# A vision tower on one core: the experts and the gate in single fp32 products in place of high and low parts, and list tables partly on GpSimd

## Chip, cores and metric

One core of one Trainium2 chip. The metric is the device time of an execution in microseconds; the median of three executions is 574.4 us (570.15 to 574.75). The engines are TensorE (PE; PEld is its weight load), VectorE (DVE), ScalarE (ACT), GpSimd (POOL) and SyncE (SP), which only issues DMAs. Each runs its own queue in order, and they wait for each other on semaphores.

## The reference, cut to what matters

Four images of 257 tokens of 256 features pass through two layers. The first has patches, attention and a gated feed-forward part; the second has linear attention, and then a mixture of experts, which the change is about:

```python
hs = x @ sw1 + sb1                                   # shared expert: 256 -> 512
shared_out = swiglu(hs) @ sw2 + sb2                  # silu(a) * b, 256 -> 256
probs = softmax(x @ gate_w + gate_b)                 # 8 experts
topk_probs, topk_idx = top_k(probs, 2)
cw = sum(one_hot(topk_idx, 8) * topk_probs[..., None], axis=2)
hr = x @ rw1[e] + rb1[e]                             # for each expert e
out_e = swiglu(hr) @ rw2[e] + rb2[e]
return shared_out + sum over e of out_e * cw[..., e]
```

`x` is the layer-normalised stream, and the result is added to the stream.

## The kernel before, in words

Everything up to the expert tiles is a list of small steps, (kind, image), sorted by hand-set times (`AT`, `timetable`, `walk`); each engine walks the same list and does its part of each step. `V_STEPS` are emptied from PSUM by VectorE, `A_STEPS` by ScalarE; the PSUM tiles `unit` go round in a ring of three, and small ones in a ring of two, so a step also waits until the step three (or two) places before it in its ring has been emptied.

Most products are "exact" in three fp32r products: each operand is split into a high part (a rounding copy) and a low part (the operand minus the high part), and `exact` (L617) multiplies high by high, high by low and low by high. For a weight the split is a step `split`: a DMA into `stage`, a copy on ScalarE (L1021), a subtraction on GpSimd (L1275), and only then the next load into that half of `stage`. Pieces 0 to 5 are the layers' weights (5 is the gate and the output biases `Ebh`, `Ebl`), pieces 6 to 14 the shared expert (`Wsh`, `Wsl`) and the eight experts (pairs in `Wall`), at the times `W2` to `W5` and `E0` to `E8`.

The mixture for image b: `ln` 3 normalises into `xn` (ScalarE, L1041) and SP stores the rows in `token_rows`; `xt` 3 transposes (TensorE, L646) and splits into `XMh` (ScalarE, L1058) and `XMl` (VectorE, L1426); `gl` makes gate logits, `gate` turns them back; `cwT` makes the softmax, the ranks, the choice `mk` and the weights `cw` (VectorE, L1569 to L1597), whose transposes on TensorE (L858) give `cwx`, used with `Ebh` and `Ebl` for the experts' output biases. `rk` counts the chosen before each token (L865 to L871). `eb` makes the tables `EB` (L1623) and `RB` (L1626), and `ls` multiplies them (L879) into lists of which token goes into which slot of which tile; `tot` makes the tile table, `pick` the row numbers `idb` and the slot weights `cws`. Between them stand the steps of the shared expert: `sa` and `sb` are the two halves of its up product, with `es` (silu, L1194) on ScalarE and the split `ehh`, `ehl` (L1367, L1368) on VectorE; `sd` is the down product with the bias rows, added to the stream `X` and stored.

Then come 24 tiles of 128 slots. GpSimd gathers the rows `xs` of a tile from `token_rows` by an indirect DMA (`fetch`, L1311), three tiles ahead; TensorE transposes them (L924), ScalarE and VectorE split them into `xsh` and `xsl`; the up product is a bias product (L937) and six fp32r products of 512 columns (L941, L942, L946), whose expert weights are addressed by a register; silu and gating give `gsl`; two transposes (L955) and a split give `hsh` and `hsl`; the down product is six products of 256 columns (L966, L967, L971); ScalarE copies to `Y`, and GpSimd adds it by an indirect DMA into `tower_out` or `second_sum` (L1331). At the end `second_sum` is folded into the output. Gathers start when `pick` is done, TensorE's tiles when all steps of the list are done.

Of the kernel before, what the change touches and what calls it, by code (L numbers as in the profile page):

```python
# [49 lines left out]
for _name, _n in (("lat", 2 * 128), ("q0", 2 * D), ("k0", D), ("v0", D), ("o0", 4 * D),  # L50
                  ("r", 2 * D), ("fk", 2 * D), ("fv", 2 * D),
                  ("q1", 2 * D), ("k1", 2 * D), ("v1", 2 * D), ("o1", 2 * D),
                  ("eb", D), ("gate", 2 * NE)):
    W_COLS[_name] = (_at, _n)
    _at += _n
# [10 lines left out]

def homes():

    pair, ffn = 2 * EXPERT, 24 * TP + 96 + 2 * NC * D
    first = 2 * EXPERT + 2 * 8 * D  # L70
    end = first + ffn + 36 * TP + 2 * NC * D + 256 + 128
    return [0, first, first + pair, pair] + [end - pair * e for e in (4, 3, 2, 1)]


N_PIECES = 6 + 1 + NE
PIECES = [("lat", "v0"), ("o0", "o0"), ("r", "fv"), ("q1", "k1"), ("v1", "o1"), ("eb", "gate")]
# [4 lines left out]
for _name, _n in (("cos", D), ("sin", D), ("mask", 128), ("rbd", 128), ("ident", 128),  # L81
                  ("mu_r", 2), ("mu_k", 2), ("bq", 2), ("bk", 2), ("tri", TC), ("ones", 128), ("valid", NC),
                  ("ids", B * NC), ("kind", 1), ("expert", 1), ("pad", 1), ("b1", 4)):
# [6 lines left out]
for _name, _n in (("gamma", D), ("bv", D), ("bo", D), ("gate_b", NE), ("before", NE * NE), ("slot", SLOTS),  # L90
# [34 lines left out]

# [5 lines left out]
def timetable():  # L131
# [31 lines left out]
    for b in range(B):  # L163
# [9 lines left out]
        for name, step in (("ln2", ("ln", 2, b)), ("xt2", ("xt", 2, b)), ("q1", ("q1", b)), ("q1", ("k1", b)),  # L173
# [3 lines left out]
                           ("wo1", ("st", 3, b)), ("ln3", ("ln", 3, b)), ("xt3", ("xt", 3, b)),  # L177
# [6 lines left out]
        yield at + AT["sd"], ("sd", b)  # L184
# [5 lines left out]
    for e in range(NE + 1):  # L190
        yield AT[f"E{e}"], ("split", 6 + e)
# [8 lines left out]
V_STEPS = {"tok", "xt", "lat", "p1", "mT", "pv", "wo", "fk", "kv", "v1", "kvm", "z", "o", "wo1", "gate", "cwT",  # L200
           "rk", "ls", "tot", "pick", "sb", "sd"}
A_STEPS = {"q", "k", "v", "p2", "xf", "r", "q1", "k1", "qe", "ke", "kT", "gl", "sa"}
# [4 lines left out]
SMALL = {"lat", "mT", "pv", "gate", "cwT", "rk", "ls", "tot", "pick"}  # L207
# [10 lines left out]
ST_NO = {s: n for n, s in enumerate(s for s in walk() if s[0] in ("tokd", "st"))}  # L218
XT_NO = {s: n for n, s in enumerate(s for s in walk() if s[0] == "xt")}
# [10 lines left out]
def transposed(ln):  # L230

    return ("xf", ln[2]) if ln[1] == 1 else ("xt",) + ln[1:]


def tower(nc, xp, w_tok, rows, cls_rows, consts, weights, experts, biases, zeros, out):
# [55 lines left out]
    n_mid = W_COLS["eb"][0] - mid0  # L291
# [8 lines left out]
    n_f, n_1 = at_q1 - mid0, W_COLS["eb"][0] - at_q1  # L300
# [76 lines left out]
    pair = 2 * EXPERT  # L377
    size_w = size1 + size3
    after_ffn = size1 + 2 * pair
    HOMES = homes()  # L380
    assert 2 * n_f == pair and size1 == pair + 2 * n_1 and HOMES[1:3] == [size1, size1 + pair]
    assert HOMES[4] >= after_ffn + 552 and HOMES[7] + pair == size_w
    g4 = ExitStack()
    sb(g4, "room_p", [128, 2 * pair])
    esl = sb(g4, "esl", [128, 2, D])
    gsl = sb(g4, "gsl", [128, 2, D])
    sb(g4, "room_q", [128, after_ffn - 2 * pair - 4 * D])
# [7 lines left out]
    gr = sb(g4, "gr", [TC, 8])  # L395
    g4.close()
    gm, gs, gr = (x[:, 0:NC] for x in (gm, gs, gr))
    Wall = sb(ctx, "Wall", [128, size_w], F32R)

    def home(e, a=0, n=EXPERT):  # L400
        return Wall[:, HOMES[e] + a:HOMES[e] + a + n]

    We = [(sb(ctx, "Wsh", [128, EXPERT], F32R)[:, :], sb(ctx, "Wsl", [128, EXPERT], F32R)[:, :])]
    We += [(home(e), home(e, EXPERT)) for e in range(NE)]
    n_eb = W_TOTAL - W_COLS["eb"][0]
    Ebh = sb(ctx, "Ebh", [128, n_eb], F32R)
    Ebl = sb(ctx, "Ebl", [128, n_eb], F32R)
    XMh = sb(ctx, "XMh", [128, 3, 2, TP], F32R)
    XMl = sb(ctx, "XMl", [128, 3, 2, TP], F32R)
# [12 lines left out]
    cw = sb(ctx, "cw", [TC, 2, NC, NE])  # L422
# [6 lines left out]
    RB = sb(ctx, "RB", [TC, 2 * NC, SLOTS])  # L429
# [28 lines left out]
    def sem(name):  # L458
# [24 lines left out]
    ge_ok, cw_ok = sem("gate_exp"), sem("expert_weights")  # L483
    dve_step = sem("vector_step")
    h_ok, mk_ok, run_ok, eb_ok, tab_ok, bias_ok = (sem("hidden_ready"), sem("chosen"), sem("chosen_so_far"),
                                                   sem("places_ready"), sem("tile_table"), sem("bias_rows_split"))
    tx_full, tx_hi, tx_lo = sem("slots_transposed"), sem("slots_high"), sem("slots_low")
    one_ok, up_full, es_ok, g_ok = sem("expert_row"), sem("up_full"), sem("silu_ready"), sem("gated")
    th_full, th_hi, th_lo = sem("gated_transposed"), sem("gated_high"), sem("gated_low")
# [35 lines left out]
    def _(sp):  # L525
# [45 lines left out]
        for step in walk():  # L571
# [1265 lines left out]
```

## Time and profile before

| | |
|---|---|
| profiled execution | 571.76 us, span 570.0 us, mean granted clock of TensorE 0.806 |
| median of three runs | 574.4 us |
| TensorE busy | 425.8 us (75%), 2628 matmul instructions |
| VectorE / ScalarE / GpSimd busy | 309.4 / 236.0 / 200.5 us |
| `pick` on TensorE, first expert transpose | 460.31 us, 468.72 us |
| last copy of a tile's result, end of span | 552.16 us, 570.0 us |

Times in rows count from the span's start. A row of the timeline gives start, duration, engine, line of the kernel, operation, tile written and tiles read, shapes, and in brackets the idle time of the engine before it and what ended that.

### The profile page before, as it was taken

To read this page: it belongs to the slowest core of one execution; us is meant where nothing else is said; L and a number is where in the kernel's file an instruction comes from. 1 tells how busy PE (TensorE), PEld (TensorE's weight loads), DVE (VectorE), ACT (ScalarE), POOL (GpSimd) and SP (SyncE) were. 2 spreads that over 40 slices of the span, in tenths; PEclk is the share of its full clock that TensorE was granted. 3 is DMA by queue.
4 is the path that set the end of the run, shared out by engine and by line. 5 is a ranking of instruction groups with operands and counts; after the bars stand their busy time and mean duration, and the time that the engine had idled before them with its cause. 6 is when DMAs were issued, how large, how long until landed. Compare 5 with 4: busy or idle time off the path is not lost.

```text
span 570.0 us, 7716 instructions
## 1 busy us (share of the span) xinstructions
PE 425.8 (75%) x2628; PEld 330.0 (58%) x2628; DVE 309.4 (54%) x694; ACT 236.0 (41%) x483; POOL 200.5 (35%) x270
## 2 busy tenths in 40 slices
PE   4266478989798889785779998855574729999970
PEld 2155265557456447563779977745574717777750
DVE  5832757545655675646642746788545833444420
ACT  0222236456445566475377485325122002433430
POOL 9731502113213321312241044125022423778751
PEclk9877679559669686977869999779766767999995
DMA  8427512332203410000010012021221010554545
GB/s 219 118 85 140 176 48 76 59 57 77 58 12 58 96 57 1 2 0 1 1 57 2 1 56 87 7 74 48 96 85 55 20 46 28 80 89 75 84 55 84
DMA packets 17099, 35.20 MB, mean 62 GB/s; under 512 B 2116, under 2 KB 13044, under 8 KB 16236
## 3 DMA queue, kind: packets, MB, share of 16 engines
q1 hardware_dynamic: 12182, 27.36, 18.0%
q0 software_dynamic: 4880, 7.35, 7.9%
q8 instruction: 22, 0.36, 0.3%
q14 instruction: 15, 0.12, 0.1%
HBM read 25.00 MB, written 11.86 MB: 65 GB/s over the span
## 4 chain that ended last, share of the span: by engine, by line
PE 51%; DVE 22%; ACT 8%; issue 6%; POOL 6%; DMA 4%; POOLq 0%; DVEq 0%; ACTq 0%
PE unit L619 7%; PE unit L620 6%; PE unit L621 6%; PE unit L750 5%; PE unit L723 4%; PE unit L740 3%; ACT xn L1041 3%; DMA xs<-token_rows,idb 3%; DVE st L1359 2%; PE unit L941 2%; DVE mx L1439 2%; PE unit L946 2%; PE unit L942 2%; DVE ehh L1367 2%; PE unit L937 2%
## 5 line engine op out<-in xcount | busy, mean ns | idle before, releaser
L1439 DVE TENSOR_REDUCE mx<-unit 86x2 f32<-86x514 f32 x96 | 63.7, 685 | 35.3 <-PE unit L723 34.7
L1131 ACT ACTIVATE P<-unit 86x516 f32<-86x516 f32 x96 | 55.2, 588 | 30.7 <-PE unit L740 30.6
L723 PE MATMUL unit<-Kst,Qst 128*86 128x258 f32 x192 | 53.9, 380 | 12.3 <-DVE mx L1439 5.3
L740 PE MATMUL unit<-Qst,Kst 128*86 128x258 f32 x192 | 50.8, 357 | 11.9 <-DVE mx L1439 7.5
L723 PEld LDWEIGHTS unit<-Kst,Qst 128*86 128x86 f32 x192 | 30.4, 202 | 40.4 <-ACT P L1131 15.5
L740 PEld LDWEIGHTS unit<-Qst,Kst 128*86 128x86 f32 x192 | 31.8, 199 | 22.7 <-DVE mx L1439 12.7
L1275 POOL TENSOR_TENSOR Wall<-stage,Wall 128x1536 fp32r<-128x1536 f32 x8 | 27.8, 3481 | 42.2 <-ACT Wall L1021 42.0
L750 PE MATMUL unit<-P,Vt 86*32 86x258 f32 (+1 forms) x384 | 40.7, 507 | 2.4 <-DVE of L1461 1.8
L1289 POOL TENSOR_TENSOR dre<-den,rec 128x258 f32<-128x258 f32 x16 | 12.0, 752 | 80.8 <-ACT rec L1077 80.8
L1259 POOL TENSOR_TENSOR nwt<-rst 86x3 f32<-86x3 f32 x20 | 3.9, 197 | 100.1 <-ACT rst L1027 100.0
L1025 ACT ACTIVATE lnv<-mv,eps 86x3 f32<-86x3 f32 x20 | 5.9, 296 | 76.9 <-DVE mv L1362 76.9
L646 PE MATMUL unit<-cst,xn 86*128 86x86 f32 x96 | 12.9, 285 | 27.9 <-ACT xn L1041 24.0
L1311 POOL DMA_INDIRECT xs<-token_rows,idb x24 | 23.8, 993 | 26.4 <-DVE idb L1678 13.8
L1716 DVE SCALAR_TENSOR_TENSOR gsl<-unit,cws,esl 128x256 f32<-128x256 f32 x24 | 11.6, 483 | 36.6 <-ACT esl L1214 36.6
L646 PEld LDWEIGHTS unit<-cst,xn 86*128 86x128 f32 x96 | 10.5, 171 | 31.1 <-ACT xn L1041 20.6
L1214 ACT ACTIVATE esl<-unit 128x256 f32<-128x256 f32 x24 | 9.2, 385 | 41.5 <-PE unit L946 41.5
L1041 ACT ACTIVATE xn<-X,mrs,rstd 86x256 f32<-86x256 f32 x48 | 25.1, 593 | 2.2 <-issue 1.7
L681 PE MATMUL unit<-wts,xps 112*86 112x256 f32 x72 | 19.3, 430 | 9.0 <-DMA xps<-patches 9.0
L1293 POOL TENSOR_TENSOR ql<-qf,qh 128x516 fp32r<-128x516 f32 x8 | 10.3, 1285 | 43.1 <-ACT qh L1120 43.1
L1331 POOL DMA_INDIRECT tower_out<-Y,idb x12 | 19.0, 1582 | 12.1 <-ACT Y L1227 10.6
L941 PE MATMUL unit<-Wall,xsh 128*128 x48 | 22.6, 470 | 0.0
L858 PE MATMUL unit<-cst,cw 86*8 86x86 f32 x12 | 2.2, 311 | 27.1 <-DVE cw L1583 27.1
(302 smaller groups left out, 1294.3 us busy)
## 6 DMA issues: line engine op xcount, KB each, us to landing
stage<-experts SPq DMA_DIRECT2D x9, 768.0 KB, 4.5
qk_scratch<-qh SPq DMA_DIRECT2D x8, 258.0 KB, 2.6
qk_scratch<-ql SPq DMA_DIRECT2D x8, 258.0 KB, 2.7
Qst<-qk_scratch SPq DMA_DIRECT2D x8, 258.0 KB
Kst<-qk_scratch SPq DMA_DIRECT2D x8, 258.0 KB
stage<-weights SPq DMA_DIRECT2D x3, 512.0 KB, 3.5
xps<-patches SPq DMA_DIRECT2D x4, 338.6 KB, 11.4
second_sum<-zeros SPq DMA_DIRECT2D x1, 1160.0 KB, 5.9
```

The lines of the kernel that those rows point to most:

```text
L619: pe.matmul(dst, lh, rh, start=first, stop=False)
L620: pe.matmul(dst, lh, rl, start=False, stop=False)
L621: return pe.matmul(dst, ll, rh, start=False, stop=last)
L723: ins = pe.matmul(u[0:TC, j, 0:TP], Qst[i % 3][:, h, tok(n // 4)], Kst[i % 3][:, h, :], start=True, stop=True)
L740: ins = pe.matmul(u[0:TC, j, 0:TP], Kst[i % 3][:, h, tok(t)], Qst[i % 3][:, h, :], start=True, stop=True)
L750: ins = pe.matmul(u[32 * j:32 * j + 32, 0, 0:TP], Vt[b % 2][0:kn, t, 8 * (i % 2) + 4 * g + j, :], P[0:kn, g, 4 * t + j, :], start=t == 0, ...
L941: pe.matmul(dst, xsh[:, t % 2, c], wh, start=False, stop=False)
L1041: ins = act.activation(xn[:, b % 2, t, :], X[:, b, t, :], ACT.Identity, bias=mrs[:, n, t:t + 1], scale=rstd[:, n, t:t + 1])
L1131: act.activation(P[:, g, k:k + 2, :], u[0:TC, :, 0:TP], ACT.Exp, scale=HD ** -0.5).then_inc(a_free, 1)
L1275: pool.tensor_tensor(lo, stage[:, p % 2, 0:n], hi[:, 0:n].bitcast(F32), ALU.subtract).then_inc(w_lo, 1)
L1311: pool.indirect_dma_start(xs[:, t % 3], None, xrows, bass.IndirectOffsetOnAxis(ap=idb[:, t:t + 1], axis=0)).then_inc(s_xs[t % 3], 16)
L1439: dve.tensor_reduce(mx[:, i % 2, n // 4, a:a + 2], u[0:TC, :, 0:T], AX, ALU.max).then_inc(v_free, 1)
```

## The change

The gate, the shared expert, the experts and the gathered rows are multiplied in single fp32 products, so the splits of these weights, of `XM`, `es`, `xs` and of the gated rows go. Experts are loaded by plain DMAs into `Wall`, three in a step `load` 0 and six in `load` 1 on SP; three experts get space of their own. `xt` 3 becomes `xm`, emptied by ScalarE alone. Piece 5 is now the biases, 1024 columns wide. The output biases of the experts become a product inside each tile, and the slot weight `cws` a scale of ScalarE's copy to `Y`; `cwT` keeps its VectorE part, but loses `cw`, its transposes and `cwx`. In `eb`, the two products that make `EB` run on GpSimd for images 0 to 2 (`places`) and on VectorE for image 3. The shared expert's steps have new times; `sd` of images 2 and 3 stands behind `pick`. After the second `es` ScalarE loads its table set for the exponential. The steps of the list before `split` 5 are the same.

```diff
-    "SH0": 160.0, "SH1": 161.5, "SH2": 165.5, "SH3": 167.5, "sd": 2.1,
-
-    "W2": 72.25, "W3": 74.25, "W4": 85.0, "W5": 128.5, "E0": 146.0, "E1": 148.5, "E2": 154.0, "E3": 160.25,
-    "E4": 161.5, "E5": 163.5, "E6": 166.0, "E7": 168.2, "E8": 170.4,
+    "SH0": 159.9, "SH1": 163.0, "SH2": 165.3, "SH3": 168.3, "SD0": 165.4, "SD1": 168.4, "SD2": 171.2, "SD3": 171.4,
+
+    "W2": 72.25, "W3": 74.25, "W4": 85.0, "W5": 128.5, "L0": 128.6, "L1": 143.6,
...
-A_STEPS = {"q", "k", "v", "p2", "xf", "r", "q1", "k1", "qe", "ke", "kT", "gl", "sa"}
+A_STEPS = {"q", "k", "v", "p2", "xf", "r", "q1", "k1", "qe", "ke", "kT", "xm", "gl", "sa"}
...
+    def places(engine):
+
+        for x in range(2):
+            ins = engine.tensor_tensor(EB[:, x].rearrange("p n (e j) -> p n e j", j=PLACES),
+                                       wi[:, x].rearrange("p k t e -> p (k t) e").unsqueeze(3).broadcast_to([TC, n6, NE, PLACES]),
+                                       oj[:, :, :].unsqueeze(2).broadcast_to([TC, n6, NE, PLACES]), ALU.mult)
+        return ins
...
+            elif kind == "load":
+                if step[1] == 0:
+                    sp.wait_ge(v_free, FREE_NO["wo", B - 1] + 1)
+                else:
+                    sp.wait_ge(stats, ST_NO["st", 2, B - 1] + 1)
+                for e in range(3) if step[1] == 0 else range(3, NE + 1):
+                    sp.dma_start(home(e, 0, EXPERT), experts[e]).then_inc(s_we if e else s_shared, 16)
...
-                    ins = exact(u[0:NE, 0, 0:TP], *w("gate", c), XMh[:, b % 3, c], XMl[:, b % 3, c], c == 0, c == 1)
+                    ins = pe.matmul(u[0:NE, 0, 0:TP], cc("gate")[:, NE * c:NE * c + NE], XM[:, b, c], start=c == 0, stop=c == 1)
...
+                for m in range(2):
+                    for c in range(2):
+                        at = 2 * D * c + 128 * m + (D if kind == "sb" else 0)
+                        ins = pe.matmul(u[:, m, 0:TP], home(0, at, 128), XM[:, b, c], start=c == 0, stop=c == 1)
+                ins.then_inc(a_full if kind == "sa" else v_full, 1)
...
+                    pe.matmul(dst, onr[:, :], bh[:, 3 * D:4 * D], start=True, stop=False)
                     for c in range(2):
-                        a = 4 * D + D * c
-                        ins = exact(dst, ehh[:, b % 2, c, tok(t)], ehl[:, b % 2, c, tok(t)], wh[:, a:a + D], wl[:, a:a + D],
-                                    False, c == 1)
+                        ins = pe.matmul(dst, es[:, b % 2, c, tok(t)], home(0, 4 * D + D * c, D), start=False, stop=c == 1)
...
-            pe.matmul(dst, one[:, t % 2, :], bh[:, :], start=True, stop=False)
-            pe.wait_ge(tx_hi, t + 1)
+            pe.matmul(dst, one[:, t % 4, :], bh[:, 0:2 * D], start=True, stop=False)
+            pe.wait_ge(tx_ok, t + 1)
             for c in range(2):
-                wh, wl = weights_of(at, 2 * D * c, 2 * D)
-                pe.matmul(dst, xsh[:, t % 2, c], wh, start=False, stop=False)
-                pe.matmul(dst, xsh[:, t % 2, c], wl, start=False, stop=False)
-            pe.wait_ge(tx_lo, t + 1)
-            for c in range(2):
-                wh, _ = weights_of(at, 2 * D * c, 2 * D)
-                ins = pe.matmul(dst, xsl[:, t % 2, c], wh, start=False, stop=c == 1)
+                ins = pe.matmul(dst, xst[:, t % 2, c], Wall[:, 2 * D * c:][:, bass.ds(at, 2 * D)], start=False, stop=c == 1)
...
+            pe.matmul(dst, one[:, t % 4, :], bh[:, 2 * D:3 * D], start=True, stop=False)
+            pe.wait_ge(th_ok, t + 1)
             for c in range(2):
-                wh, wl = weights_of(at, 4 * D + D * c, D)
-                pe.matmul(dst, hsh[:, t % 2, c], wh, start=c == 0, stop=False)
-                pe.matmul(dst, hsh[:, t % 2, c], wl, start=False, stop=False)
-            pe.wait_ge(th_lo, t + 1)
-            for c in range(2):
-                wh, _ = weights_of(at, 4 * D + D * c, D)
-                ins = pe.matmul(dst, hsl[:, t % 2, c], wh, start=False, stop=c == 1)
+                ins = pe.matmul(dst, hst[:, t % 2, c], Wall[:, 4 * D + D * c:][:, bass.ds(at, D)], start=False, stop=c == 1)
...
+                if b == 1:
+                    act.preload_act_table_set("natural_log_exp_and_others")
...
-                act.activation(Y[:, n % 3], DN[:, n % 2, 0:D], ACT.Copy).then_inc(y_ok, 1)
+                act.activation(Y[:, n % 3], DN[:, n % 2, 0:D], ACT.Identity, scale=cws[:, n:n + 1]).then_inc(y_ok, 1)
...
+            elif kind == "eb" and step[1] < B - 1:
+                b = step[1]
+                pool.wait_ge(at_ok, b + 1)
+                if b:
+                    pool.wait_ge(v_full, V_NO["ls", b - 1] + 1)
+                places(pool).then_inc(eb_ok, 1)
...
-                link(dve.tensor_copy(cwx[0:NE, b, :], u[0:NE, 0, 0:TP]))
-                dve.tensor_tensor(cwx[64:64 + NE, b, :], u[0:NE, 0, 0:TP], cwx[0:NE, b, :].bitcast(F32),
-                                  ALU.subtract).then_inc(v_free, 1)
...
+                at_done = (dve.tensor_tensor(wi[:, 1], which[:, :, :, :], gp[:, :, :].unsqueeze(1).broadcast_to(b4), ALU.mult))
+                at_done.then_inc(at_ok, 1)
+                dve.wait_ge(at_ok, b + 1)
+                if b == B - 1:
+                    places(dve).then_inc(eb_ok, 1)
...
-                split(ehh[:, b % 2], ehl[:, b % 2], es[:, b % 2], h_ok)
...
-                dve.scalar_tensor_tensor(gsl[:, t % 2], UP[:, t % 2, D:2 * D], cws[:, t:t + 1], esl[:, t % 2],
-                                         ALU.mult, ALU.mult).then_inc(g_ok, 1)
+                dve.tensor_tensor(gsl[:, t % 2], UP[:, t % 2, D:2 * D], esl[:, t % 2], ALU.mult).then_inc(g_ok, 1)
...
+                dve.tensor_copy(hst[:, n % 2].rearrange("p c s -> p (c s)"), TH[:, n % 2, 0:2 * SLOTS]).then_inc(th_ok, 1)
```

## Rows read from the trace of the kernel before

**Rows 1.** Busy time by stage; after POOL: granted clock, DMA share, GB/s.

```profile
326.00:369.00 43.00, 39.54 (x270) 34.34 (x268) 25.79 (x72) 26.27 (x54) 14.98 (x27) 0.92 0.15 50
...
388.00:408.00 20.00, 9.93 (x73) 9.69 (x72) 13.50 (x27) 7.49 (x12) 8.57 (x9) 0.74 0.30 97
408.00:460.30 52.30, 32.65 (x214) 31.54 (x212) 34.25 (x75) 10.95 (x13) 13.74 (x4) 0.74 0.14 46
460.30:468.70 8.40, 0.62 (x4) 0.54 (x5) 0.70 (x4) 0.00 (x0) 3.14 (x3) 0.58 0.29 78
468.70:478.70 10.00, 9.67 (x24) 6.10 (x24) 2.56 (x7) 2.19 (x6) 2.86 (x3) 0.50 0.13 39
478.70:550.00 71.30, 69.90 (x371) 53.46 (x370) 30.98 (x88) 28.77 (x87) 51.08 (x39) 1.00 0.45 71
```

**Rows 2.** Waits, 326 to 470 us: total, times, longest.

```profile
PE unit L858 <- DVE cw L1583: 27.1, 4, 10.1
...
ACT XMh L1058 <- PE unit L646: 20.6, 3, 13.0
```

**Rows 3.** Timeline of TensorE, 369 to 420 us.

```profile
376.49 0.59 PE L858 MATMUL unit<-cst,cw 86*8 86x86 f32 x3 [7.56 <-DVE cw L1583]
...
403.25 0.59 PE L858 MATMUL unit<-cst,cw 86*8 86x86 f32 x3 [10.07 <-DVE cw L1583]
...
408.00 0.61 PE L646 MATMUL unit<-cst,xn 86*128 86x86 f32 x6
```

**Rows 4.** Groups of VectorE, 326 to 470 us: total us, mean ns.

```profile
L1367 DVE CAST ehh<-es 128x516 fp32r<-128x516 f32 x4 | 9.5, 2364 | 0.1
L1368 DVE TENSOR_TENSOR ehl<-es,ehh 128x516 fp32r<-128x516 f32 x4 | 6.0, 1512 | 0.1
L1623 DVE TENSOR_TENSOR EB<-wi,oj 86x432 f32<-86x432 f32 x8 | 4.5, 601 | 0.1
...
L1616 DVE TENSOR_TENSOR oj<-jj,row 86x54 f32<-86x54 f32 x4 | 4.1, 1023 | 0.0
```

**Rows 5.** Timeline of all engines, 352 to 392 us.

```profile
370.73 3.42 POOL L1275 TENSOR_TENSOR Wall<-stage,Wall 128x1536 fp32r<-128x1536 f32 x1
...
371.16 3.02 DVE L1571 TENSOR_TENSOR gp<-ge,gr 86x24 f32<-86x24 f32 x1
```

**Rows 6.** Groups of ScalarE (326 to 470 us) and of GpSimd: total us, mean ns.

```profile
L1021 ACT ACTIVATE Wall<-stage 128x1536 fp32r<-128x1536 f32 x8 | 11.7, 1478 | 0.0
...
L1275 POOL TENSOR_TENSOR Wall<-stage,Wall 128x1536 fp32r<-128x1536 f32 x8 | 27.8, 3481 | 42.2 <-ACT Wall L1021 42.0
```

**Rows 7.** Timeline of TensorE, 326 to 369 us: fp32 products, starts 0.435 us apart.

```profile
331.54 0.60 PE L797 MATMUL unit<-q1s,neg 128*128 128x258 f32 x2
331.97 0.60 PE L796 MATMUL unit<-q1f,rbd 128*128 128x258 f32 x2
332.41 0.60 PE L797 MATMUL unit<-q1s,neg 128*128 128x258 f32 x2
```

**Rows 8.** Timeline of TensorE, one expert tile.

```profile
521.44 0.38 PE L924 MATMUL unit<-cst,xs 128*128 128x128 f32 x2
521.75 0.50 PE L937 MATMUL unit<-bh,one 40*128 40x512 f32 x1
522.18 0.51 PE L941 MATMUL unit<-Wall,xsh 128*128 x1
522.52 0.39 PE L942 MATMUL unit<-Wall,xsh 128*128 x1
522.75 0.39 PE L941 MATMUL unit<-Wall,xsh 128*128 x1
...
524.62 0.38 PE L924 MATMUL unit<-cst,xs 128*128 128x128 f32 x2
```

**Rows 9.** Timeline of GpSimd in the expert tiles.

```profile
522.32 1.59 POOL L1331 DMA_INDIRECT tower_out<-Y,idb  x1 [0.30 <-ACT Y L1227]
...
525.51 1.58 POOL L1331 DMA_INDIRECT second_sum<-Y,idb  x1 [0.30 <-ACT Y L1227]
```

More of the change, by code:

```diff
@@ L64 @@
 N_OUT = B * TP + SLOTS
+N_BIAS = 4 * D
 def homes():
-    pair, ffn = 2 * EXPERT, 24 * TP + 96 + 2 * NC * D
+    ffn = 24 * TP + 96 + 2 * NC * D
     first = 2 * EXPERT + 2 * 8 * D
     end = first + ffn + 36 * TP + 2 * NC * D + 256 + 128
-    return [0, first, first + pair, pair] + [end - pair * e for e in (4, 3, 2, 1)]
-N_PIECES = 6 + 1 + NE
-PIECES = [("lat", "v0"), ("o0", "o0"), ("r", "fv"), ("q1", "k1"), ("v1", "o1"), ("eb", "gate")]
+    return ([end, end + EXPERT, end + 2 * EXPERT, 0, EXPERT]
+            + [first + EXPERT * e for e in range(4)])
+N_PIECES = 6
+PIECES = [("lat", "v0"), ("o0", "o0"), ("r", "fv"), ("q1", "k1"), ("v1", "o1")]
 C_COLS = {}
@@ L189, in timetable @@
         yield AT[f"W{p}"], ("split", p)
-    for e in range(NE + 1):
-        yield AT[f"E{e}"], ("split", 6 + e)
+    for n in range(2):
+        yield AT[f"L{n}"], ("load", n)
 def walk():
@@ L218 @@
 ST_NO = {s: n for n, s in enumerate(s for s in walk() if s[0] in ("tokd", "st"))}
+_walk = list(walk())
+ST_BEFORE_BIAS = sum(s[0] in ("tokd", "st") for s in _walk[:_walk.index(("split", len(PIECES)))])
 XT_NO = {s: n for n, s in enumerate(s for s in walk() if s[0] == "xt")}
@@ L395, in tower, with home @@
     gr = sb(g4, "gr", [TC, 8])
+    RB = sb(g4, "RB", [TC, 2 * NC, SLOTS])
     g4.close()
+    assert gating + 552 + 2 * NC * SLOTS <= size1 + sizeA
     gm, gs, gr = (x[:, 0:NC] for x in (gm, gs, gr))
-    Wall = sb(ctx, "Wall", [128, size_w], F32R)
-    def home(e, a=0, n=EXPERT):
+    Wall = sb(ctx, "Wall", [128, size_w + 3 * EXPERT])
+    def home(e, a, n):
         return Wall[:, HOMES[e] + a:HOMES[e] + a + n]
[L403 to L409, printed above, removed]
+    bh = sb(ctx, "bh", [40, N_BIAS], F32R)
+    onr = sb(ctx, "onr", [40, TC], F32R)
+    XM = sb(ctx, "XM", [128, B, 2, TP])
     es = sb(ctx, "es", [128, 2, 2, TP])
-    ehh = sb(ctx, "ehh", [128, 2, 2, TP], F32R)
-    ehl = sb(ctx, "ehl", [128, 2, 2, TP], F32R)
-    cwx = sb(ctx, "cwx", [128, B, TP], F32R)
     glf = sb(ctx, "glf", [NE, TP])
@@ L629, in w @@
             a -= start
-            width = {"lat": 128, "gate": NE}.get(name, D)
+            width = {"lat": 128}.get(name, D)
             a += c * width
@@ L662, in feature_major @@
             return ins
-        def up(u, at, wh, wl, xh, xl, n):
-            for m in range(2):
-                for c in range(2):
-                    a = 2 * D * c + at + 128 * m
-                    ins = exact(u[:, m, 0:n], wh[:, a:a + 128], wl[:, a:a + 128], xh[:, c], xl[:, c], c == 0, c == 1)
-            return ins
         pe.wait_ge(s_wt, 16)
@@ L925, in turn_rows @@
             ins.then_inc(tx_full, 1)
-        def weights_of(at, a, n):
-            return [Wall[:, part * EXPERT + a:][:, bass.ds(at, n)] for part in range(2)]
         def up_rows(t, at):
@@ L975, in _ @@
         pe.wait_ge(a_free, len(A_NO))
[L976 to L977 removed]
+        pe.wait_ge(s_we, 16 * NE)
+        pe.wait_ge(off_ok, 1)
         turn_rows(0)
@@ L1810, in _layout @@
     const("b1", b1[0].reshape(4, 128).T)
+    const("gate", halves(w["L1_ffn_gate_w"]))
     rows = np.zeros((1, R_TOTAL), f)
```

231 lines of the change are left out of this document (85 added, 146 removed), and 2 rows, old and new, of the table AT.

## The prediction, made before the change was run

> **What bounds the kernel now.** I read first the busy time by stage [rows 1], then the waits of the last 140 us before the expert tiles and their places on TensorE [rows 2, 3], then VectorE's groups and its timeline there [rows 4, 5], and last one expert tile on TensorE and on GpSimd [rows 8, 9]. The change touches one weight piece at 285 us and nothing before it, so the argument starts at 326 us, where the second layer's images meet the gating. From there to 460.3 us it is a chain of short steps in a fixed order: in the third stretch TensorE is busy 9.93 of 20 us, in the fourth 32.65 of 52.3 and VectorE 34.25 [rows 1]. The waits say which link is late. TensorE waits four times, 27.1 us in all, for VectorE's `cw`, and ScalarE waits 20.6 us for transposes that stand behind that wait in TensorE's order [rows 2]. `cw` itself is short; VectorE comes to it late because it is held inside short instructions. `ehh`, `ehl` and `oj` have means of 2364, 1512 and 1023 ns [rows 4], and the timeline shows how: `gp`, 24 elements wide, lasts 3.02 us while GpSimd subtracts the halves of an expert's weights for 3.42 us [rows 5]. A TensorE that stood idle comes back at the lower clock: mean granted clock 0.74 in the third and fourth stretch, 0.50 in the first two expert tiles, 1.00 after them [rows 1] (1.00 is 2.4 GHz, 0.50 is 1.2 GHz). From 478.7 us on TensorE is busy 69.9 of 71.3 us, and GpSimd's issues repeat every 3.19 us against a tile of 3.18 us: both are at their limit [rows 1, 8, 9].
>
> **Prices.** An fp32 product of 258 columns is two matmul instructions and takes 0.435 us [rows 7]; an fp32r product takes 0.23 us for 512 columns [rows 8], so 0.12 for 258. One fp32 product (0.435) stands against three of high and low parts (0.36): TensorE gets more work, 0.075 us for each product of 258 columns. What goes away is on ScalarE, VectorE and GpSimd: a copy of an expert is 1.48 us on ScalarE and its subtraction 3.48 us on GpSimd, nine of each (eight in the rows, the shared expert's pair is alike) [rows 6].
>
> The Trainium skill speaks against the change here: its page "FP8 and Floating Point Precision", section TensorE Precision Notes, gives true fp32 four passes through the array. The trace shows a ratio of 3.6. By four full passes the tile below would be some 0.3 us longer and the sum about 6 us higher, 555 us (an estimate from that page); the row decides.
>
> **Part by part, up to `pick`.** I follow the order of the steps, since each queue runs it in that order.
> Bias piece: ScalarE's copy grows from 272 to 1024 columns, at 1478 ns for 1536 columns [rows 6] about 0.7 us more in front of a normalisation: +0.7. GpSimd's subtraction for it takes the place of a smaller one and two memsets; I cost that at nothing, and it is up to 2 us if VectorE is held by it.
> 326 to 369 us: two weight copies leave ScalarE, the transposes of `cw` leave TensorE, so image 1's transposes no longer wait behind it, and `XMl` leaves VectorE, 0.7 us an image. TensorE is busy 39.5 of 43 us [rows 1], so little more than its 3.5 idle us can come: -4, bounds -2 and -5.
> 369 to 388 us: the wait for `cw` of image 1 was 7.56 us [rows 3], 2.84 of it `gp` held by GpSimd [rows 5]. Now image 2's transposes start as soon as its rows are normalised; what is late next is GpSimd's chain for that normalisation, some 2 us of small instructions. -7, bounds -5 and -8.
> 388 to 408 us: the third wait, 10.07 us, and 4.7 us of the shared expert's last product (403.25 to 408.00), which stood ahead of image 3's transposes [rows 3] and now stands behind them. Late next is image 3's normalisation behind the first `es` on ScalarE. -13, bounds -9 and -15.
> 408 to 460.3 us: four `ehh` and `ehl` go (0.4 and 0.7 us each when not held) and VectorE is held three times less, by some 3 us each [rows 4]; the last two shared results move behind `pick`. What remains on TensorE at the higher clock is 24 products of 258 columns (images 1 to 3, 10.4 us), two down products of nine instructions (2.9 us each), and about 9 us of lists, ranking and gate that stay: 25 us, interleaved with ranking, lists and tile table on VectorE. Walking the order I get 32 us if TensorE stays at 2.4 GHz and 41 us if each idle stretch puts it back to 1.2 GHz for a while, as now [rows 1]. From 52.3 that is -20 or -11; I take -10, since each hop between engines costs a little that I walked at nothing; bounds -6 and -19.
> Lists on GpSimd: for three images two products of 432 elements leave VectorE (601 ns each [rows 4]) and cost GpSimd 0.98 us each, at 3481 ns for 1536 columns [rows 6]. Behind them on GpSimd wait the normalisation chain of a later image and the next list; for them waits `ls`, which stands behind `wo1` or the shared expert on TensorE. That cover gone, they cost 1 us an image. I take nothing.
> Loads: the experts come in two bursts of DMAs on SP, three and six, and no load waits for a subtraction any more. Queued behind the six is the store of image 0's normalised rows, which nobody needs for some 30 us. Nothing.
> Sum: -34 + 0.7, bounds -22 and -47.
>
> **From `pick` on.** Today 8.4 us lie between `pick` and the first expert transpose [rows 1], filled by the first gather. Two shared results now run on TensorE in that gap, 5.8 us at the higher and 11.6 at the lower clock, and an add on VectorE follows: +2, bounds 0 and +5. In return TensorE is not idle before the tiles: the first two, 10 us at 0.50 today [rows 1], take some 7 us at 1.00: -3, bounds -3.5 and +2. The fourth gather waits on GpSimd for the store of the last shared result, and the adds of results queue behind it: +1, bounds 0 and 2.5.
> A tile: today 3.18 us [rows 8], made of 0.31 for two transposes, 0.43 for the bias with the gap behind it, and fp32r products. After: 0.31 + 0.43 + two fp32 products of 512 columns at 0.86 + 0.25 for the other two transposes + 0.12 for the new bias product + two of 256 columns at 0.43 = 3.71 us. The gap of 0.11 after the first product with an address from a register (0.34 against 0.23 [rows 8]) lies under a longer product now; if each of the four such products showed 0.08 us more, a tile would be 4.0 us. Today's 22 tiles at clock 1.00 take 71.3 us, 3.24 each with their waits for gathers [rows 1]; those waits go, since GpSimd needs 3.19 of 3.71 us. 22 x 0.47 = +10, bounds +9 and +16. The scale that moves to ScalarE's copy of the result, and the copies that take the place of VectorE's subtractions, lie beside TensorE. The tail (last adds, fold) stays.
>
> **Sum.** -34 + 0.7 + 2 - 3 + 1 + 10 = -23.3 on the profiled execution's 571.8 us: 548.5 us. That execution lies 2.6 us under the median of the three runs and inside their spread of 4.6; I leave the forecast on it.
>
> **Rivals.** (1) TensorE stays at the higher clock through the whole gating, since its order has fewer waits: -47 before `pick`, about 536 us. For it: 1.00 wherever it is not starved [rows 1]; against it: the last image's ranking, lists and table are serial on VectorE and starve it anyway. (2) VectorE's serial work rules that stretch and the moved steps buy little: -20, some 562 us. For it: VectorE's 34 of 52 us [rows 1]; against it: a third of that is time held. (3) The change doesn't free VectorE, because the list products on GpSimd hold it as the weights did. The rows bear the mechanism out [rows 5]; its price is GpSimd's instruction of about 1 us, twice an image, or four times that if their patterns of four dimensions are slow on GpSimd: +3 to +12, some 556 us. The Trainium skill, page "SBUF — State Buffer", section Who interferes with whom, has the rule: a VectorE instruction with two inputs in SBUF and a GpSimd one that reads SBUF shut each other out for a whole instruction; the trace agrees (`gp`, 3.02 us), and by it `RB` would be held. (4) Slower: the tiles are TensorE's alone now, and if its clock fell to 1.2 GHz in the loop, a tile would be near 7 us and the loop 80 us longer, about 618 us. It decides from a mean tile of 4.75 us, where 22 x 1.51 eats what the rest gains. Against it: the stretch from 478.7 us on is at 1.00 [rows 1], and TensorE will have fewer gaps.
>
> **How the numbers follow.** Forecast 0.58 (541 to 557), rival 1 0.16, rival 2 0.14, rival 3 0.08, rival 4 0.04. 1%, 5.7 us, is about what a measurement of this kernel can tell from no change. The range of 534 to 564 leaves out the far ends of rivals 1 to 3 and all of 4. Faster 0.92; same 0.04 from the ends of rivals 2 and 3; slower 0.04, rival 4.
>
> **What would show it.** Right: no VectorE instruction over 2 us between 326 us and `pick`; no wait for `cw`; `pick` at 420 to 435 us; a tile of 3.7 us at clock 1.00 without waits for gathers; the first tiles already at 1.00. Wrong: a tile under 3.5 or over 4 us, list products over 2 us each on GpSimd, or a new wait of TensorE between 380 us and `pick` (for `es`, for the lists) as long as the one removed.

## The result and the profile after

The changed kernel takes 565.1 us (median of four runs, 559.6 to 565.8) where the kernel before took 573.6 beside it: ratio 0.984, interval 0.980 to 0.988. The forecast was 548.5, its range 534 to 564. The direction was right; about 15 us of the forecast gain of 23 are missing. The profiled execution took 564.75 us with a span of 562.2, 7.8 less than the span before. Ratios compare fast executions only: one of the four executions of the kernel before with 128 rows, the profiled one, was over 1.5% longer than the fastest of them and is not in its ratio.

First the busy time by stage, as in [rows 1]: stretch in us, its length, busy time of TensorE, its weight loads, VectorE, ScalarE, GpSimd with their instructions, granted clock, DMA share, GB/s.

```profile
326.00:369.00 43.00, 38.84 (x282) 34.06 (x281) 28.17 (x79) 25.29 (x57) 12.92 (x32) 0.99 0.32 123
369.00:388.00 19.00, 17.77 (x97) 13.87 (x95) 10.83 (x39) 6.52 (x13) 4.01 (x9) 0.76 0.06 17
385.85:423.81 37.96, 30.91 (x165) 23.38 (x165) 21.34 (x75) 6.29 (x11) 2.62 (x2) 0.89 0.07 21
408.00:424.00 16.00, 12.80 (x61) 9.51 (x62) 9.69 (x32) 0.84 (x2) 0.00 (x0) 0.82 0.05 16
...
436.00:450.00 14.00, 6.59 (x21) 2.96 (x19) 1.68 (x6) 1.89 (x6) 2.83 (x3) 0.87 0.16 48
450.00:456.00 6.00, 6.00 (x15) 2.88 (x15) 1.03 (x3) 1.22 (x4) 0.00 (x0) 0.73 0.08 22
456.00:538.00 82.00, 82.00 (x277) 45.04 (x277) 20.40 (x59) 22.07 (x59) 49.56 (x38) 1.00 0.38 61
```

The third stretch goes from image 3's transposes to `pick`, and the fourth is its end. The gating is no longer starved: between these two steps TensorE is busy 30.91 of 37.96 us, where it was busy 32.65 of 52.3 (408.00 to 460.3 us in [rows 1]). The last stretch is the tiles: TensorE has no gap in it, and GpSimd, which was at its limit before [rows 9], works 49.56 of 82 us. The longest waits of TensorE from 326 to 480 us (engine, line, waited for: us in all, times, longest):

```profile
PE unit L910 <- DMA xs<-token_rows,idb: 6.2, 1, 6.2
PE unit L648 <- ACT xn L1011: 4.1, 2, 3.6
PE unit L873 <- DVE acc L1598: 3.2, 1, 3.2
PE unit L850 <- DVE mk L1552: 3.2, 1, 3.2
```

The wait for `cw`, 27.1 us before [rows 2], is gone, and those behind the first line are short, 3.6 us at most. The long one is the first line: gathered rows. TensorE's timeline shows where it lies:

```profile
435.79 0.44 PE L910 MATMUL unit<-cst,xs 128*128 128x128 f32 x2 [1.04 <-DVE X L1646]
...
442.60 0.38 PE L931 MATMUL unit<-cst,gsl 128*128 128x128 f32 x2
449.19 0.69 PE L910 MATMUL unit<-cst,xs 128*128 128x128 f32 x2 [6.21 <-DMA xs<-token_rows,idb]
...
450.53 3.31 PE L922 MATMUL unit<-Wall,xst 128*128 x4
```

The first expert transposes come at 435.79 us, 32.9 earlier than before. Two tiles run at the higher clock, then TensorE stands still for 6.2 us and the third runs at the lower one: its up products take 3.31 us, in later tiles 1.98. GpSimd's timeline names the cause:

```profile
429.18 0.95 POOL L1283 DMA_INDIRECT xs<-token_rows,idb  x1 [0.30 <-issue]
446.39 0.94 POOL L1283 DMA_INDIRECT xs<-token_rows,idb  x1 [16.26 <-DMA tower_out<-X]
```

The row at 446.39 us is the fourth gather. It waits for the store of the last image's base rows (the stream `X` with its shared result, written to `tower_out`). VectorE has added the last shared result at 434.78 + 0.95 = 435.73 us; its store lands 10.7 us later.

One tile in the steady part, beside [rows 8], also on TensorE:

```profile
501.26 0.50 PE L919 MATMUL unit<-bh,one 40*128 40x512 f32 x1
501.69 1.98 PE L922 MATMUL unit<-Wall,xst 128*128 x4
503.51 0.38 PE L931 MATMUL unit<-cst,gsl 128*128 128x128 f32 x2
503.82 0.38 PE L939 MATMUL unit<-bh,one 40*128 40x256 f32 x1
504.13 1.13 PE L942 MATMUL unit<-Wall,hst 128*128 x4
505.10 0.38 PE L910 MATMUL unit<-cst,xs 128*128 128x128 f32 x2
505.41 0.50 PE L919 MATMUL unit<-bh,one 40*128 40x512 f32 x1
```

Read the distances of the starts, since ends overlap: bias 0.43, up 1.82, transposes 0.31, the new bias 0.31, down 0.97, transposes 0.31, together 4.15 us, where 3.71 was forecast. The spans compare like this (after less before, us):

| from, to | measured | forecast |
|---|---|---|
| start to 326 us (rows before the change's reach, and the bias piece) | +2.2 | +0.7 |
| to the statistics of image 2 (before: 366.80) | -6.0 | -4 |
| to those of image 3 (387.34) | -2.6 | -7 |
| to image 3's transposes (408.00) | -15.8 | -13 |
| to `pick` (460.31; after: 423.81) | -14.3 | -10 |
| `pick` to the first expert transposes | +3.6 | +2 |
| to the third tile's bias product | +4.0 | -2 |
| from there to the last tile's, 21 tiles (68.2; after: 88.6) | +20.4 | +10 |
| to the end of the span | +0.7 | 0 |

Up to the tiles the sum is -32.9 where the forecast had -31.3. What failed lies in the tiles: 6 us in front of the third, 10 in the rest.

### The profile page after: what moved, and what is told of

The parts are those of the page before. It is cut to its first block, busy times and chain, and to the rows that moved or that the text cites. A ratio compares the mean times of both kernels' runs of the same rounds, so it can differ in the third digit from the quotient of the medians.

```text
span 562.2 us, 7171 instructions
## 1 busy us (share of the span) xinstructions
PE 450.6 (80%) x2468; PEld 314.4 (56%) x2468; DVE 267.5 (48%) x638; ACT 219.4 (39%) x450; POOL 176.4 (31%) x266
## 4 chain that ended last, share of the span: by engine, by line
PE 44%; DVE 17%; POOL 12%; issue 10%; ACT 8%; DMA 7%; POOLq 0%; DVEq 0%; ACTq 0%
PE unit L621 6%; PE unit L744 5%; PE unit L623 5%; PE unit L622 5%; PE unit L717 4%; DMA second_sum<-Y,idb 3%; PE unit L734 3%; DVE st L1331 3%; POOL tower_out L1303 3%; PE unit L901 3%; ACT xn L1011 2%; POOL xs L1283 2%; PE unit L888 2%; POOL second_sum L1303 2%; DVE mx L1411 2%
## 5 line engine op out<-in xcount | busy, mean ns | idle before, releaser
L922 PE MATMUL unit<-Wall,xst 128*128 x96 | 48.9, 633 | 0.0
L1664 DVE TENSOR_TENSOR gsl<-unit,esl 128x256 f32<-128x256 f32 x24 | 10.2, 425 | 73.8 <-ACT esl L1186 73.8
L675 PE MATMUL unit<-wts,xps 112*86 112x256 f32 x72 | 21.3, 463 | 9.7 <-DMA xps<-patches 9.7
L942 PE MATMUL unit<-Wall,hst 128*128 x96 | 27.1, 405 | 0.0
L922 PEld LDWEIGHTS unit<-Wall,xst 128*128 128x128 f32 x96 | 16.8, 194 | 18.2 <-issue 18.2
L1303 POOL DMA_INDIRECT second_sum<-Y,idb x12 | 18.9, 1579 | 17.5 <-ACT Y L1192 16.4
```

What stands on the lines that cost most here:

```text
L922: ins = pe.matmul(dst, xst[:, t % 2, c], Wall[:, 2 * D * c:][:, bass.ds(at, 2 * D)], start=False, stop=c == 1)
L1303: pool.indirect_dma_start(second if t % 2 else out, bass.IndirectOffsetOnAxis(ap=idb[:, t:t + 1], axis=0), Y[:, t % 3], None, compute_op=A ...
```

## Experiments

Two theories for the tiles: the late gather costs the first part, and something in each tile that the forecast did not price costs the second. For that something there were two candidates in the rows: the gap behind a bias product (0.43 for 512 columns that take 0.23, [rows 8]) might come from the number of rows, 40 among products of 128, or from the address out of a register and the wait that stand behind it. Gains are given as differences of the ratios to the kernel before, times 572 us; the changed kernel has 0.984 in its first and 0.988 in its second measurement (below), so each gain is a pair.

**The wait for the stores, moved.**
```diff
-        for b in range(1, B):
-            pool.wait_ge(s_base[b], 16)
         for n in range(TILES + 2):
             if n + 3 < TILES:
                 fetch(n + 3)
             t = n - 2
+            if t == 0:
+                for b in range(1, B):
+                    pool.wait_ge(s_base[b], 16)
```


> The changed kernel with one thing moved: GpSimd's wait for the stores of images 1 to 3 stands in front of its first add, not in front of its fourth gather. Theory (the gather stands behind the last store, which lands 10.6 us after it is issued because two stores of 258 KB share the queue at 49 GB/s): the wait of 6.2 us for gathered rows at 443 us goes, the first tiles stay at granted clock 1.00, and the third tile's up products take 2.0 us, not 3.3; time 8 us (6 to 9) below the changed kernel, some 556.5. The tile stays at 4.15 us. Rival (the gather itself is late because the stores fill the DMA engines): the wait moves by 1 to 2 us only, time 563 to 565.

554.4 us, ratio 0.971 (0.966 to 0.976): 8 to 10 us under the changed kernel. In the trace the third tile follows without a wait and at the higher clock:
```profile
441.75 0.49 PE L919 MATMUL unit<-bh,one 40*128 40x512 f32 x1
442.17 1.98 PE L922 MATMUL unit<-Wall,xst 128*128 x4
```
From the first expert transposes to the end of the span it is 118.5 us, 126.4 in the changed kernel. The gather was late for the place of the wait alone; the rival falls.

**Bias products on 128 rows.**
```diff
-    one = sb(g0, "one", [40, 4, SLOTS], F32R)
+    one = sb(g0, "one", [128, 4, SLOTS], F32R)
...
-    bh = sb(ctx, "bh", [40, N_BIAS], F32R)
-    onr = sb(ctx, "onr", [40, TC], F32R)
+    bh = sb(ctx, "bh", [128, N_BIAS], F32R)
+    onr = sb(ctx, "onr", [128, TC], F32R)
...
-    own = sb(ctx, "own", [40, TILES])
+    own = sb(ctx, "own", [128, TILES])
...
+                dve.memset(own[:, :], 0.0)
...
-    biases = np.zeros((40, N_BIAS), f)
+    biases = np.zeros((128, N_BIAS), f)
```


> The changed kernel with the bias products on 128 rows, the added 88 rows zero, where they had 40; nothing else. Theory A (TensorE does not load weights beside a running product when the number of rows changes, so each bias product costs about 0.17 us ahead of it and 0.20 behind it on top of its columns): a tile falls from 4.15 to 3.4 us (0.31 to 0.13 for each pair of transposes, 0.43 to 0.23 and 0.31 to 0.12 for the two bias products), time 16 us lower, some 549. Theory B (the gap behind a bias product comes from the wait that stands there, or from the address out of a register): tile 4.15 us, time 565. GpSimd needs 3.18 us a tile and would not bind in either.

547.7 us, ratio 0.957 (0.951 to 0.962): 16 to 18 us under the changed kernel. (`onr` puts the bias product of the shared results on 128 rows too; those lie ahead of the tiles.) One tile of it:
```profile
500.35 0.48 PE L919 MATMUL unit<-bh,one 128*128 128x512 f32 x1
500.67 1.88 PE L922 MATMUL unit<-Wall,xst 128*128 x4
502.38 0.38 PE L931 MATMUL unit<-cst,gsl 128*128 128x128 f32 x2
502.52 0.36 PE L939 MATMUL unit<-bh,one 128*128 128x256 f32 x1
502.72 1.03 PE L942 MATMUL unit<-Wall,hst 128*128 x4
503.58 0.38 PE L910 MATMUL unit<-cst,xs 128*128 128x128 f32 x2
503.72 0.48 PE L919 MATMUL unit<-bh,one 128*128 128x512 f32 x1
```
The tile takes 3.37 us against 4.15. Each bias product loses 0.17 us in front of it (the transposes take 0.14, not 0.31), 0.11 behind it, and 0.11 in the first expert product after it (1.82 to 1.71, 0.97 to 0.86): 0.39 in all, twice. Theory A has the size right; the last 0.11 it had not named. Its reason, weights that are not loaded beside a running product, no run here shows by itself.

**The address written into the instruction.**
```diff
-                ins = pe.matmul(dst, xst[:, t % 2, c], Wall[:, 2 * D * c:][:, bass.ds(at, 2 * D)], start=False, stop=c == 1)
+                ins = pe.matmul(dst, xst[:, t % 2, c], Wall[:, at + 2 * D * c:at + 2 * D * c + 2 * D], start=False, stop=c == 1)
...
-                at[t] = pe.value_load(tab[0:1, t:t + 1], min_val=0, max_val=max(HOMES))
+                at[t] = HOMES[1 + t % NE]
```


> The changed kernel with the weights' place in the expert tiles written into the instructions, one of the eight homes in turn, where it was a register's value read from the tile table; each tile so takes some expert's weights, not its own expert's. Theory A (an address out of a register costs 0.11 us behind the first product that uses it; four such instructions in a run take 1.82 and 0.97 us, where 1.71 and 0.86 are their columns): the tile falls by 0.22 to 3.93 us, the bias gaps stay at 0.20 and 0.19; time 5 us lower, some 560. Theory B (the register is also what makes the gap behind the bias products): tile 3.55 us, time 551.

562.95 us in one run, and the tile did not move:
```profile
501.02 1.98 PE L922 MATMUL unit<-Wall,xst 128*128 128x512 f32 x4
...
505.17 1.98 PE L922 MATMUL unit<-Wall,xst 128*128 128x512 f32 x4
```
4.15 us from one up product to the next. Both expectations missed. The register costs TensorE no time here; the 0.11 that I had put down to it belongs to the change of rows, as the run with 128 rows shows.

**Up and down products in single fp32r products**, alone and with the wait moved.
```diff
-    xst = sb(g0, "xst", [128, 2, 2, SLOTS])
-    hst = sb(g0, "hst", [128, 2, 2, SLOTS])
+    xst = sb(g0, "xst", [128, 2, 2, SLOTS], F32R)
+    hst = sb(g0, "hst", [128, 2, 2, SLOTS], F32R)
...
-                ins = pe.matmul(dst, xst[:, t % 2, c], Wall[:, 2 * D * c:][:, bass.ds(at, 2 * D)], start=False, stop=c == 1)
+                ins = pe.matmul(dst, xst[:, t % 2, c], Wall[:, 2 * D * c:][:, bass.ds(at, 2 * D)].bitcast(F32R), start=False, stop=c == 1)
...
```


> The changed kernel with the expert tiles' up and down products as single fp32r products: the low parts of rows and weights are left out there. It prices the fp32 products. Theory (an fp32 product of 512 columns is two instructions of 0.43 us where an fp32r one is 0.23; TensorE sets the tile): TensorE would need 0.60 instead of 1.82 us for the up products and 0.35 instead of 0.97 for the down products, 2.3 us a tile, and GpSimd's 3.18 us a tile becomes the limit: 21 tiles 20 us shorter, time some 543. Rival (something else than the products sets the tile, the chain of copies on ScalarE and VectorE for one): tile above 3.6 us, time above 553.

> The changed kernel with GpSimd's wait for the stores in front of its first add, and the tiles' up and down products as single fp32r products (low parts of rows and weights left out). Theory (the clock fell to 0.50 in the run with fp32r products because TensorE stood idle for 7.5 us before the third tile, and it only failed to come back): without that idle time the clock stays at 1.00, GpSimd's 3.18 us sets the tile, time some 535. Rival (lighter tiles leave TensorE idle for a part of each, and the clock falls for that, with or without the long wait): clock 0.50 in the loop, tile 3.96 us, time some 546.

553.65 and 550.06 us, one run each; a tile takes 3.96 us in both, and neither came to GpSimd's limit. The second one by stage:
```profile
440.00:460.00 20.00, 19.22 (x50) 11.06 (x49) 5.26 (x15) 5.54 (x14) 9.24 (x7) 0.50 0.31 62
460.00:480.00 20.00, 20.00 (x53) 11.77 (x51) 5.17 (x15) 6.06 (x16) 13.01 (x11) 0.50 0.40 66
480.00:500.00 20.00, 20.00 (x52) 11.69 (x50) 5.17 (x15) 6.17 (x16) 12.87 (x10) 0.50 0.39 67
```
The granted clock is 0.50 to the end of the loop, though no wait over 1.3 us lies between `pick` and the tiles and TensorE is busy throughout. So the second run's rival is right in the clock and the tile, but the idle part of each tile that it gives as the reason is not in these rows; why the clock stays down is not shown by these runs. In the first run the clock is 0.50 from 440 us on as well, so its 3.96 us too are TensorE's at the lower clock, and not a chain on other engines. The price of fp32 at equal clock stays unmeasured in a whole tile.

**Both edits together**, the wait moved and the bias products on 128 rows.

> The changed kernel with both edits of before: GpSimd's wait for the stores in front of its first add, and bias products on 128 rows. Theory (two separate causes: the late gather, and the weight loads that a change of the row count leaves uncovered): the gains of the two runs add, 7.8 and 15.7 us; tile 3.37 us from the first one on, granted clock 1.00, no wait of TensorE for gathered rows; time 24 us below the changed kernel, some 539. Rival (the adds on GpSimd, 3.19 us a tile and now started later against a faster TensorE, become the limit): TensorE waits for rows or for the results' buffers, time above 543.

537.9 us, ratio 0.937 (0.931 to 0.944): 27 to 29 us under the changed kernel, where the two edits gave 23 to 27 by themselves. The tile takes 3.37 us at granted clock 1.00, and the waits for gathered rows are 2.2 us in all; in the run with 128 rows alone the wait for the fourth gather had been 8.7 us. The gains add up, so the two causes are separate, and this version beats both kernels.

**The kernel before with its bias product on 128 rows** (the same edit for the one bias product that its tile has).

> The kernel before with the tile's bias product on 128 rows where it had 40 (added rows zero). Theory (GpSimd's 3.19 us a tile, add and gather, is the limit there, TensorE's tile only as long): TensorE's part of a tile falls by 0.39 us to 2.8, the tile stays at 3.19 with TensorE waiting for gathered rows, time within 2 us of the kernel before. Rival (TensorE alone sets the tile): tile 2.8 us, time 8 us lower.

566.0 us (median of the three executions in the ratio), ratio 0.988 (0.982 to 0.995), 3 to 10 us lower: more than the theory, within the rival's reach. The trace parts them; it is of the fourth execution, of 570.8 us, with a span only 1.0 us under that of the kernel before. TensorE's bias products and GpSimd's issues:
```profile
484.10 0.48 PE L937 MATMUL unit<-bh,one 128*128 128x512 f32 x1
486.96 0.48 PE L937 MATMUL unit<-bh,one 128*128 128x512 f32 x1
491.79 0.48 PE L937 MATMUL unit<-bh,one 128*128 128x512 f32 x1
```
```profile
498.47 1.58 POOL L1331 DMA_INDIRECT second_sum<-Y,idb  x1 [0.30 <-issue]
500.36 0.99 POOL L1311 DMA_INDIRECT xs<-token_rows,idb  x1 [0.31 <-issue]
501.65 1.58 POOL L1331 DMA_INDIRECT tower_out<-Y,idb  x1 [0.30 <-issue]
```
Tiles take 2.75 to 2.86 us, then TensorE waits for GpSimd, which issues without a pause every 3.18 us. The 21 tiles take 67.9 us, 68.2 before. So the loop did not get shorter, as the theory says. In this execution the first two tiles take 7.6 us for 10.0 and the end 0.6 us less, while `pick` comes 2.3 us later; where the other executions gained their 3 to 10 us, no trace shows. The cost of the 40 rows was there before the change, and hidden under GpSimd.

**List tables back on VectorE.**
```diff
-            elif kind == "eb" and step[1] < B - 1:
...
-                places(pool).then_inc(eb_ok, 1)
...
-                if b == B - 1:
-                    places(dve).then_inc(eb_ok, 1)
+                places(dve).then_inc(eb_ok, 1)
```


> The changed kernel with the list tables of all four images on VectorE, as in the kernel before, none on GpSimd. Theory (off the path: the products lie beside TensorE's work either way): the pick and the time stay within 1.5 us of the changed kernel. Rival A (the list tables on GpSimd are part of the gain before the pick): time 2 to 4 us above it. Rival B (GpSimd's 1.3 us per product holds VectorE or the normalisation behind it): time 2 to 4 us below it.

567.5 us, ratio 0.993 (0.989 to 0.997): 3 to 5 us above the changed kernel by the ratios and 2 to 3 by the medians, which is rival A's size. But the profiled span is the same 562.2 us, and its `pick` comes at 422.72, 1.1 us earlier. This is not decided; the term is under 1% either way, and rival B falls.

**Shared results of images 2 and 3 ahead of the pick.**
```diff
-    "SD2": 171.2, "SD3": 171.4,
+    "SD2": 168.45, "SD3": 170.4,
```


> The changed kernel with the shared results of images 2 and 3 ahead of the pick again, where the kernel before had them. Theory (behind the pick they make the last store late, and with it the fourth gather): the pick comes 2 to 4 us later, the wait for gathered rows in front of the third tile falls from 6.2 us to under 2 us, the first expert transposes follow the pick by some 8 us as in the kernel before; time 1 to 5 us below the changed kernel. Rival (TensorE idle between pick and first transposes brings the first tiles to granted clock 0.50, as in the kernel before, and the later pick is paid in full): time 2 to 4 us above it.

558.2 us, ratio 0.977 (0.970 to 0.983), 6.6 us under the changed kernel of the same call. The pick is at 429.44 us, 7.3 later than in that run, the first expert transposes 3.0 later after a wait of 7.1 us for the first gather, and from there to the end it is 119.8 us, 128.0 in that run. The wait in front of the third tile is gone. The move behind `pick` won 3 us at the front and lost 8 behind; the theory holds, with larger sizes on both sides.

**One bias product on 128 rows** (the up bias reads the first 40 of them), and **both on 40 rows, side by side** (the down bias of tile n-2 is issued right ahead of the up bias of tile n).
```diff
+        def down_bias(t):
+            if t >= 2:
+                pe.wait_ge(y_ok, t - 1)
+            pe.matmul(DN[:, t % 2, 0:D], one[:, t % 4, :], bh[:, 2 * D:3 * D], start=True, stop=False)
...
         def up_rows(t, at):
+            if t >= 2:
+                down_bias(t - 2)
```


> The changed kernel with the new bias product, that of the down rows, on 128 rows; the bias product of the up rows stays on 40. Theory (each product with another row count than its neighbours costs 0.39 us by itself; the forecast had 0.12 us for the new one): a tile takes 3.76 us, close to the 3.71 forecast, and time is some 8 us below the changed kernel, 557. Rival (one product of 40 rows in a tile is enough to spoil it): tile above 4.0 us.

> The changed kernel with its two bias products of 40 rows one right behind the other in a tile: the down bias of tile n-2 stands in front of the up bias of tile n. No product is taken away. Theory (it is the change of the row count that costs, twice for each stretch of 40 rows): only one pair of changes is left in a tile, which falls from 4.15 to some 3.76 us, time 8 us lower, 557. Rival (a product of 40 rows costs its 0.39 us wherever it stands): tile 4.15 us, time 565.

549.1 and 552.1 us, one run each (in both the `pick` came early, at 416.98 and 419.85, so that the whole time flatters them). The tile tells: 3.77 us in the first and 3.76 in the second, where the changed kernel has 4.15. First the one with the down bias on 128 rows, then the one with the two side by side:
```profile
493.70 0.50 PE L919 MATMUL unit<-bh,one 40*128 40x512 f32 x1
494.13 1.98 PE L922 MATMUL unit<-Wall,xst 128*128 x4
495.95 0.38 PE L931 MATMUL unit<-cst,gsl 128*128 128x128 f32 x2
496.09 0.36 PE L939 MATMUL unit<-bh,one 128*128 128x256 f32 x1
496.30 1.02 PE L942 MATMUL unit<-Wall,hst 128*128 x4
```
```profile
492.61 0.38 PE L917 MATMUL unit<-bh,one 40*128 40x256 f32 x1
492.83 0.39 PE L927 MATMUL unit<-bh,one 40*128 40x512 f32 x1
493.15 1.99 PE L930 MATMUL unit<-Wall,xst 128*128 x4
494.98 0.38 PE L939 MATMUL unit<-cst,gsl 128*128 128x128 f32 x2
495.19 1.03 PE L947 MATMUL unit<-Wall,hst 128*128 x4
```
In the second no product is left out and none has more rows, yet 0.39 us are gone. It is the change of the row count between neighbours that costs, not the product of 40 rows. The runs show it for 40 rows among 128 alone.

**The changed kernel once more.**

> The changed kernel itself once more, without an edit, beside the other runs of this call. If the runs of the edits can be compared with it across calls, its ratio to the kernel before lies within 0.980 to 0.989, tile 4.15 us, wait for gathered rows 6 to 9 us. If the profiled run of it was an odd one, the wait or the tile differ.

564.7 us, ratio 0.988 (0.982 to 0.994), with a tile of 4.15 us and a wait of 6.2 us, as expected. The first profile was no odd one.

## Why the prediction missed

**Bias piece** (+0.7): +0.4 between the statistics on its two sides. Another 1.8 us had gathered by 67 us into the run, in steps that the change leaves as they are (only the load of the constants is larger there, 578 KB for 570). Such shifts of the front are large: over the runs above `pick` lies between 416.98 and 426.57 us in kernels that differ only behind it or in the bias piece.

**326 us to `pick`** (-34, bounds -22 and -47): -38.7. The sum is right, and so is the mechanism as far as the rows tell it; no run takes its parts from one another. `pick` at 423.8 us lies in the stated 420 to 435, there is no wait for `cw`, and no VectorE instruction over 2 us. That the sum came out within 5 us is in part luck: of the four stretches three lie outside their own bounds (-6.0 against -2 to -5, -2.6 against -5 to -8, -15.8 against -9 to -15), and they made up for one another; from 369 to 388 us the granted clock was 0.76. Rivals 1 and 2 fall: the clock is 0.82 in the last 16 us before `pick`, so it does not stay high, and `pick` moved by more than 20 us.

**Lists on GpSimd** (nothing; rival 3): the two products of an image take 2.63 us for an estimate of 1.96, and they are not alike. These are the rows of image 1; those of images 0 and 2 read the same:

```profile
376.74 0.95 DVE L1588 TENSOR_TENSOR RB<-at,row 86x768 f32<-86x768 f32 x1
376.79 1.72 POOL L504 TENSOR_TENSOR EB<-wi,oj 86x432 f32<-86x432 f32 x1 [9.89 <-DVE wi L1583]
378.47 0.94 POOL L504 TENSOR_TENSOR EB<-wi,oj 86x432 f32<-86x432 f32 x1
```

`RB` starts 0.05 us ahead of the first product and takes 0.95 us, as it does for image 3 with GpSimd idle. The first product takes 1.72 us, and the second, with `RB` done, 0.94, close to the estimate of 0.98. So GpSimd was held, for some 0.78 us, and not VectorE. The rule cited from the Trainium skill, page "SBUF — State Buffer", section Who interferes with whom, that two such instructions shut each other out, agrees with these rows. Rival 3 let the wrong one of the two wait. It has nothing to explain either: these stretches took 4.7 us less than forecast.

**`pick` to the first transposes** (+2; bounds 0 and +5): +3.6, inside its bounds.

**First tiles and fourth gather** (-3 and +1; bounds to +2 and +2.5): +4.0, 6 us off the forecast. The two upper bounds together would cover it, but not for the reason given. This step failed. I had seen that the fourth gather waits for the last store, and put 1 us on that wait with no row for the store. What was not priced is the store: the two shared results that I moved behind `pick` put two stores of 258 KB one behind the other, and the last lands 10.7 us after it may start. Moving that one wait gives 8 to 10 us back.

**The tile** (3.71 us, +10, bounds +9 and +16): 4.15 us, +20.4 with the slow third tile. This is the step that did most to make the forecast wrong, and a tile over 4 us was one of its own signs of that. (The terms of the sum for a tile add up to 3.69, not 3.71; that changes the forecast by 0.4 us.) The two fp32 products were sized right: 0.855 and 0.43 us a piece in the run with 128 rows (1.71 and 0.86 for two), 0.86 and 0.43 in the sum. What was mis-sized is the new bias product: 0.12 us by its columns, where it costs 0.20 on 128 rows, of which the 0.08 over the columns stay unexplained, and another 0.39 for the changes from 128 to 40 rows and back. The row was there: [rows 8] has 0.43 us for the old bias product, of which 0.23 are columns, and I carried the rest along as "the gap behind it" without asking whether the new product would have one too. The run with only that product on 128 rows gives 3.77. I had also put 0.11 us down to addresses from a register and called them hidden; a fixed address showed them unchanged.

On the four passes of fp32 that the Trainium skill gives (page "FP8 and Floating Point Precision", section TensorE Precision Notes): 512 columns four times at granted clock 1.00 (2.4 GHz) are 0.853 us, an estimate from that page, and 0.855 is measured. The trace agrees with it. My 555 us by that page multiplied an fp32r product with its overhead (0.23 us) by four, and was no consequence of the rule; with my own prices it even gives 0.2 us a tile, not 0.3.

**Rival 4** (the loop at the lower clock) did not come: the granted clock is 1.00 from 456 us on. The versions with fp32r tiles did run their loop at 0.50.

## What to carry to other kernels

A small product among large ones can cost more than its columns: look at the distance of the starts around an existing one of its shape, and ask whether a new one brings the same gap again. Here zero rows that make all products alike were worth twice what the whole change gained (16 to 18 us against 8.5). When work is moved behind a point, follow its stores too, up to whoever waits for them on another engine's queue; and when a limit such as GpSimd's 3.18 us a tile is relieved by a longer tile, costs that it used to cover come out.

## What the hardware showed unexpectedly

A bias product of 40 rows between products of 128 costs TensorE 0.39 us more than the same product on 128 rows (0.17 ahead of it, 0.11 behind it and 0.11 in the product that follows); two of 40 side by side cost that once. A VectorE instruction that started 0.05 us ahead of a GpSimd one lengthened it from 0.94 to 1.72 us and lost nothing itself. Expert tiles of lighter fp32r products ran the whole loop at granted clock 0.50 with TensorE busy in every stretch, while the fp32 ones ran at 1.00; the kernel before, with three fp32r products for each, came back to 1.00 after two tiles [rows 1]. Stores of one image's base rows, 258 KB, are slow: the last of two landed 10.7 us after its rows were ready, while stores of the same size in the first layer landed 2.5 us after they were issued. The first row below, from the profile's page, ends with their size and the median time to landing. The second is a stretch in which only such a store of base rows was under way: all 16 DMA engines together were busy for 0.14 of it, about as much as two of them would be, and moved 48 GB/s. Why the store keeps so few busy, no run shows.

```profile
qk_scratch<-qh SPq DMA_DIRECT2D x8, 258.0 KB, 2.5
...
440.00:444.00 4.00, 2.99 (x10) 1.28 (x8) 1.39 (x5) 1.04 (x3) 0.00 (x0) 1.00 0.14 48
```
